# Second context attention: keys and values in three fp32r products, values stored twice with every other head zero, and one more division on ScalarE

**Profile.** The page is one execution under the profiler, slowest core; times in us unless marked ns, Lnnn a source line. Parts: engine busy times, 40 slices in busy tenths (PEclk is TensorE's granted clock), DMA queues, the critical chain, the costliest instruction groups (busy, mean ns, idle before and its releaser), DMA issues.

```text
span 556.8 us, 12725 instructions
## 1 busy us (share of the span) xinstructions
PE 506.0 (91%) x5050; PEld 428.5 (77%) x5050; DVE 418.4 (75%) x1166; ACT 288.7 (52%) x588; POOL 116.9 (21%) x130
## 2 busy tenths in 40 slices
PE   5889999889899986999899999996899979999997
PEld 4668877677674865778778677775889879999897
DVE  3789899969775578546797699997896986874653
ACT  3257766351326875485342476772435245955650
POOL 0128653600010000000000399994000000000000
PEclk9979999599799997988999999999999999999999
DMA  8960000000020000400000910000020002242001
GB/s 266 417 256 3 3 2 2 2 2 0 1 77 1 1 2 1 98 1 1 2 2 1 374 80 1 2 2 1 2 78 1 2 2 77 77 152 77 0 2 39
DMA packets 8395, 29.36 MB, mean 53 GB/s; under 512 B 1808, under 2 KB 3472, under 8 KB 6032
## 3 DMA queue, kind: packets, MB, share of 16 engines
q1 hardware_dynamic: 8336, 28.55, 14.2%
HBM read 28.02 MB, written 0.52 MB: 51 GB/s over the span
## 4 chain that ended last, share of the span: by engine, by line
PE 67%; DVE 20%; ACT 6%; issue 3%; DMA 2%; SPq 1%; DVEq 0%; ACTq 0%
PE psum L568 23%; PE psum L549 14%; PE psum L610 7%; DVE RC L1583 5%; PE psum L596 4%; PE psum L580 3%; PE psum L630 3%; PE psum L713 3%; PE psum L559 2%; DMA RA<-in_q_w 2%; ACT RC L1122 2%; PE psum L662 1%; PE psum L540 1%; PE psum L727 1%; DVE PR L2007 1%
## 5 line engine op out<-in xcount | busy, mean ns | idle before, releaser
L1122 ACT ACTIVATE RC<-BIG,nbias 128x2048 bf16<-128x2048 uint16 x31 | 62.0, 2000 | 20.5 <-DVE nbias L1531 17.5
L1583 DVE TENSOR_SCALAR RC<-BIG,cand 128x2048 bf16<-128x2048 uint16 x93 | 70.6, 814 | 0.0
L580 PEld LDWEIGHTS psum<-onesb,RC 128*128 128x128 bf16 x1488 | 43.5, 97 | 14.5 <-issue 7.4
L580 PE MATMUL psum<-onesb,RC 128*128 128x1 bf16 x1488 | 45.8, 164 | 5.7 <-DVE RC L1583 4.0
L2193 POOL TENSOR_SCALAR PR<-PR,rinv 128x256 f32<-128x256 f32 x48 | 46.8, 988 | 11.6 <-DVE rinv L1740 11.5
L2165 POOL TENSOR_SCALAR PR<-PR,rinv 128x256 f32<-128x256 f32 x32 | 36.8, 1167 | 35.4 <-DVE rinv L1685 35.4
L1142 ACT ACTIVATE PR<-PR,nmx 128x256 f32<-128x256 f32 x64 | 32.0, 500 | 19.4 <-DVE nmx L1731 19.3
L549 PE MATMUL psum<-FT,RC 128*128 128x256 f32 x128 | 31.6, 401 | 3.6 <-DVE RC L1630 2.2
L549 PE MATMUL psum<-FT,RA 128*128 128x256 f32 x112 | 29.7, 419 | 3.4 <-ACT FT L1111 3.4
L1104 ACT ACTIVATE lnv<-mv,eps 128x2 f32<-128x2 f32 x20 | 5.8, 292 | 50.3 <-DVE mv L1436 47.0
L549 PE MATMUL psum<-CTX,RA 128*128 128x256 f32 x128 | 31.8, 394 | 0.0
(11 more groups left out here) (278 smaller groups left out, 1254.9 us busy)
## 6 DMA issues: line engine op xcount, KB each, us to landing
RA<-in_fw SPq DMA_DIRECT2D x8, 1024.0 KB, 4.9
RC<-in_ffn_w SPq DMA_DIRECT2D x2, 1024.0 KB, 11.6
RA<-in_lin_w SPq DMA_DIRECT2D x2, 1024.0 KB, 18.4
CTX<-in_ctx SPq DMA_DIRECT2D x1, 1792.0 KB, 16.2
rows<-in_rows SPq DMA_DIRECT2D x1, 1674.0 KB, 6.9
RB<-in_mask SPq DMA_DIRECT2D x2, 512.0 KB, 6.2
RC<-in_eq_w SPq DMA_DIRECT2D x1, 1024.0 KB, 4.8
RC<-in_ek_w SPq DMA_DIRECT2D x1, 1024.0 KB, 6.9
```

Of the source, the lines that this page charges most:

```text
L580: ins = pe.matmul(ps[:, q:q + 1], smask[:, q, i * P:(i + 1) * P], onesb[:], start=(i == 0), stop=(i == 15))
L1122: act.activation(smask[:, 0, :], KEY[:, 0, :], ACT.Sign, bias=nbias[:], accum_out=signs[:])\
L1583: dve.tensor_scalar(smask[:, q, :], key(q, phase), cand[:, q:q + 1], None, ALU.is_lt)\
```

**Starting point.**

| | before |
|---|---|
| time, median of 3 runs | 566.52 us (563.92 to 567.34) |
| the profiled execution's own time | 558.63 us |
| its span | 556.8 us |
| mean granted TensorE clock | 0.963 |
| busy share: TensorE matmul / weight load | 91% / 77% |
| busy share: VectorE, ScalarE, GpSimd | 75%, 52%, 21% |
| chain that ended last: TensorE, VectorE, ScalarE | 67%, 20%, 6% |

**Reference program.**

```python
def _L1_xattn_ref(query, key, value, mask, Wq, bq, Wk, bk, Wv, bv, Wo, bo):
    N_HEADS, D_K = 16, 16                      # 256 units
    q = jnp.einsum('bsd,hdk->bhsk', query, Wq) + bq[None, :, None, :]
    k = jnp.einsum('bsd,hdk->bhsk', key, Wk) + bk[None, :, None, :]
    v = jnp.einsum('bsd,hdk->bhsk', value, Wv) + bv[None, :, None, :]
    scores = jnp.einsum('bhqk,bhmk->bhqm', q, k) / jnp.sqrt(D_K)
    scores = jnp.where(mask == 0.0, -1000000000.0, scores)
    attn = jax.nn.softmax(scores, axis=-1)
    h = jnp.einsum('bhqm,bhmk->bhqk', attn, v)
    h = h.transpose(0, 2, 1, 3).reshape(query.shape[0], query.shape[1], 256)
    return h @ Wo + bo

x = x + _L0_xattn_ref(_layernorm(x), ctx_1024, ...)        # first context attention, feed-forward
x = x + _L0_attn_ref(_layernorm(x), ...)                   # retention
x = x + _L0_ffn_ref(_layernorm(x), ...)                    # weights changed by a search for thresholds
x = x + _L1_xattn_ref(_layernorm(x), ctx_1024, ctx_1024, mask_Bx1xSxS2_ff1, ...)
x = x + _L1_attn_ref(_layernorm(x), ...)                   # causal attention
x = x + _L1_ffn_ref(_layernorm(x), ...)                    # eight experts, two chosen
```

**Modification.** The keys and values of the second context attention are projected from a high part (rounded to fp32r) and a low part (the rest) of both the context and the weights, in three products of high with high, high with low and low with high. ScalarE makes the high parts and GpSimd the low parts, around the end of the search; GpSimd also clears the new store of values, and the experts' weights are loaded only after the last values are made, because the context's high part lies where they go. The values are stored twice, in one copy with the odd heads zero and in the other with the even heads zero, so that the product sums both heads of a pair in PSUM into 64 columns; VectorE then adds only the bias. ScalarE divides the second pair in three of the four groups instead of two. The core of the diff:

```diff
@@ -298,15 +298,15 @@
                 one("CTX", 2, NB * SK),
-                one("KQV", 4096))
+                one("KQV", 4096),
+                one("RA", 7168))
     with ExitStack() as earlier:
-        FV, FK, BIG, RB, RC, CTX, KQV = region(earlier, "", F32)
-    FVr, FKr, BIGr, RBr, RCr, CTXr, KQVr = region(ctx, "_r", F32R)
+        FV, FK, BIG, RB, RC, CTX, KQV, RA = region(earlier, "", F32)
+    FVr, FKr, BIGr, RBr, RCr, CTXr, KQVr, RAr = region(ctx, "_r", F32R)
     X = sb("X", [P, NT, D])
...
     FT = sb("FT", [P, 2, T])
-    RA = sb("RA", [P, 7168])
     PR = sb("PR", [P, 4, 512])
@@ -370,7 +370,8 @@
     QD = KQV[:, 2048:2560].rearrange("p (b c h n) -> p b c h n", b=2, c=2, h=2)
-    QP = KQV[:, 2048:2560].rearrange("p (b c g n) -> p b c g n", b=2, c=2, g=2)
+    QP = KQV[:, 1024:1536].rearrange("p (b c g n) -> p b c g n", b=2, c=2, g=2)
+    d_values = KQV[:, 2048:4096].rearrange("p (b g c n) -> p b g c n", b=2, g=2, c=2)
     a_wv, a_so, a_wq, a_wk, a_wcv, a_mo = (part(RA, 512 * i, 2, 256) for i in range(6))
@@ -379,8 +380,11 @@
     c_w2 = [part(RC, 2048, 8, 256), part(RC, 6144, 8, 256)]
-    d_wq, d_wk, d_wv, d_wo = (part(RA, 512 * i, 2, 256) for i in range(4))
+    d_wq, d_raw_wk, d_raw_wv, d_wo = (part(RA, 512 * i, 2, 256) for i in range(4))
     d_mask = part(RB, 0, NB, SK)
+    d_ctx = [part(RAr, 2048, 2, NB * SK), CTXr]
+    d_kv_raw, d_kv = RA[:, 512:1536], [RAr[:, 6144:7168], RAr[:, 512:1536]]
+    d_wk, d_wv = ([part(w, 512 * i, 2, 256) for w in d_kv] for i in range(2))
@@ -513,6 +517,7 @@
             load(e_raw[i], name, A[name].rearrange("p k n -> p (k n)"))
+        finished(sp, ("dV", NB - 1))
         for e in range(NE):
@@ -596,6 +601,26 @@
             ins.then_inc(filled((p + "V", i)), 1)
+
+        def split_keys(i):
+            pe.wait_ge(S("d_w_low"), 1)
+            pe.wait_ge(S("d_ctx_low"), 1 + i // 2)
+            ps = claim(pe, ("dK", i)).rearrange("p (c n) -> p c n", c=2)
+            tok = slice(i * SK, (i + 1) * SK)
+            for c in range(2):
+                for k in range(2):
+                    ins = split_matmul(ps[:, c, :], lambda a: d_wk[a][:, k, c * P:(c + 1) * P],
+                                       lambda b: d_ctx[b][:, k, tok], k == 0, k == 1)
+            ins.then_inc(filled(("dK", i)), 1)
+
+        def split_values(i):
+            ps = claim(pe, ("dV", i)).rearrange("p (c n) -> p c n", c=2)
+            for kt in range(2):
+                tok = slice(i * SK + kt * P, i * SK + (kt + 1) * P)
+                for k in range(2):
+                    ins = split_matmul(ps[:, kt, :], lambda a: d_ctx[a][:, k, tok],
+                                       lambda b: d_wv[b][:, k, :], k == 0, k == 1)
+            ins.then_inc(filled(("dV", i)), 1)
@@ -697,8 +722,8 @@
                     pe.wait_ge(S("d_scaled"), 4 * b + s + 1)
-                    if s > s0:
-                        pe.wait_ge(S("d_scaled_act"), 2 * b + s // 2 + 1)
+                    if s > 0:
+                        pe.wait_ge(S("d_scaled_act"), 3 * b + s)
                     turned_probs(("dPT", b, s), PR[:, s, :])
@@ -721,13 +746,14 @@
                 for c in range(2):
-                    for kc in range(2):
+                    for n, (kc, g) in enumerate(((0, 0), (0, 1), (1, 0), (1, 1))):
                         for s in range(4):
                             j = 4 * c + s
-                            ins = pe.matmul(ps[32 * s:32 * s + 32, c * P:(c + 1) * P],
-                                            VB[:, b % 2, kc, 32 * j:32 * j + 32],
-                                            d_turned[b % 2][:, s, c * 256 + kc * P:c * 256 + (kc + 1) * P],
-                                            start=(kc == 0), stop=(kc == 1))
+                            at = c * 256 + kc * P + g * SQ
+                            ins = pe.matmul(ps[32 * s:32 * s + 32, c * SQ:(c + 1) * SQ],
+                                            d_values[:, b % 2, g, kc, 32 * j:32 * j + 32],
+                                            d_turned[b % 2][:, s, at:at + SQ],
+                                            start=(n == 0), stop=(n == 3))
                 ins.then_inc(filled(("dO", b)), 1)
@@ -737,11 +763,11 @@
                     if s0 == 0 and i + 1 < NB:
-                        keys("d", d_wk, i + 1)
+                        split_keys(i + 1)
                     if s0 == 0 and i > 1:
...
                     if s0 == 2 and i < NB:
-                        values("d", d_wv, i)
+                        split_values(i)
@@ -909,10 +935,10 @@
         ffn_out("c1", "c2", 1, 1, 4, c_hid[1], c_w2[1], [(1, 4)], lambda: d_turned_input(0))
-        loaded("xq_w", "xk_w", "xv_w")
+        loaded("xq_w")
         written(pe, ("dT", 0))
         fm(("dq", 0), d_wq, 0, FT, half[0])
-        keys("d", d_wk, 0)
+        split_keys(0)
         d_turned_input(1)
@@ -1136,6 +1162,17 @@

+        def values_by_parity(b):
+            if b >= 2:
+                finished(act, ("dO", b - 2))
+            else:
+                act.wait_ge(S("d_zeros"), 1)
+            ps = finished(act, ("dV", b)).rearrange("p (m g n) -> p m g n", g=2, n=16)
+            for g in range(2):
+                dst = d_values[:, b % 2, g].rearrange("p c (m g n) -> p (c m) g n", g=2, n=16)
+                ins = act.activation(dst[:, :, g, :], ps[:, :, g, :], ACT.Copy)
+            ins.then_inc(taken(("dV", b)), 1)
+
         def exponentials(b, n_s, s, src, r):
@@ -1192,7 +1229,8 @@
                     if s == 3:
-                        values_of("d", b)
+                        values_by_parity(b)
+                        scale_last(b, 2)
                         scale_last(b, 3)
@@ -1313,11 +1351,22 @@
         search()
+        def high_context(i):
+            tok = slice(i * 2 * SK, (i + 1) * 2 * SK)
+            act.activation(d_ctx[0][:, :, tok], CTX[:, :, tok], ACT.Copy).then_inc(S("d_ctx_high"), 1)
+
         act.activation(warm[:], eps[:], ACT.Gelu_apprx_tanh)
+        act.wait_ge(S("ld_xk_w"), 16)
+        act.wait_ge(S("ld_xv_w"), 16)
+        act.activation(d_kv[0], d_kv_raw, ACT.Copy).then_inc(S("d_w_high"), 1)
+        high_context(0)
+        high_context(1)
         act.wait_ge(S("b1_perturbed"), 1)
...
                 gelu(1, h, f)
+                if h == 0 and f % 2:
+                    high_context(2 + f // 2)
         act.preload_act_table_set(TABLE)
@@ -1419,7 +1468,7 @@
         parts = [0]
-        scratch = KQV[:, 2048:4096]
+        scratch = KQV[:, 0:2048]
@@ -1649,24 +1698,11 @@

-        def attended_first(b):
-            ps = finished(dve, ("aO", b))[:, 0:2 * SQ].rearrange("p (c n) -> p c n", c=2)
-            bias = cols[:, COL_AT["cv_b"]:COL_AT["cv_b"] + 2]
+        def attended(p, b, vb):
+            ps = finished(dve, (p + "O", b))[:, 0:2 * SQ].rearrange("p (c n) -> p c n", c=2)
+            bias = cols[:, COL_AT[vb]:COL_AT[vb] + 2]
             dve.tensor_tensor(FT[:, :, b * SQ:(b + 1) * SQ], ps, each(bias, SQ), ALU.add)\
-               .then_inc(taken(("aO", b)), 1)
-
-        def attended(p, b, even, vb):
-            ps = finished(dve, (p + "O", b)).rearrange("p (c g n) -> p c g n", c=4, g=2)
-            tok = slice(b * SQ, (b + 1) * SQ)
-
-            for c in range(2):
-                ins = dve.tensor_scalar(FT[:, c, tok], ps[:, c, 0, :], hmask[:, even:even + 1], col(vb, c),
-                                        ALU.mult, ALU.add)
-            link(ins)
-            ins = dve.scalar_tensor_tensor(out=FT[:, :, tok], in0=ps[:, 0:2, 1, :],
-                                           scalar=hmask[:, even + 1:even + 2], in1=FT[:, :, tok],
-                                           op0=ALU.mult, op1=ALU.add)
-            ins.then_inc(taken((p + "O", b)), 1)
+               .then_inc(taken((p + "O", b)), 1)
@@ -2188,7 +2224,7 @@
                 pool.wait_ge(S("d_rinv"), 4 * b + s + 1)
-                for pr in range(2 - s % 2):
+                for pr in range(1 if s else 2):
                     at = PR[:, s, pr * 256:(pr + 1) * 256]
@@ -2224,6 +2260,15 @@
                     .then_inc(S("b_qk"), 1)
+        written(pool, ("bwo", 1))
+        pool.memset(d_values, 0.0).then_inc(S("d_zeros"), 1)
+        pool.wait_ge(S("d_w_high"), 1)
+        pool.tensor_tensor(d_kv[1], d_kv_raw, d_kv[0], ALU.subtract).then_inc(S("d_w_low"), 1)
+        for i in range(4):
+            pool.wait_ge(S("d_ctx_high"), i + 1)
+            tok = slice(i * 2 * SK, (i + 1) * 2 * SK)
+            pool.tensor_tensor(d_ctx[1][:, :, tok], CTX[:, :, tok], d_ctx[0][:, :, tok], ALU.subtract)\
+                .then_inc(S("d_ctx_low"), 1)
         second_attention()
```

More of the change, by code:

```diff
@@ L504, in _ @@
         load(d_wq, "xq_w")
-        load(d_wk, "xk_w")
-        load(d_wv, "xv_w")
+        load(d_raw_wk, "xk_w")
+        load(d_raw_wv, "xv_w")
         load(d_wo, "xo_w")
@@ L1708, in first_attention @@
                         normalise(0, Y, Z, norms[0], "a_z2", "ln2_g", "ln2_b")
-                        attended_first(i - 1)
```

(5 more changed lines are left out.)

**Outcome.** The kernel now needs 1.2% more time.

| | before | after |
|---|---|---|
| time, median | 565.22 us (558.92 to 567.34, 4 runs) | 569.03 us (568.72 to 571.62, 4 runs) |
| ratio to before, 95% interval | | 1.012 (1.0067 to 1.0172) |
| the profiled execution's own time / its span | 558.63 / 556.8 us | 568.89 / 567.1 us |
| mean granted TensorE clock | 0.963 | 0.943 |
| busy share: TensorE, VectorE, ScalarE, GpSimd | 91%, 75%, 52%, 21% | 90%, 75%, 52%, 22% |

What follows compares the result with a forecast made beforehand. Mid-attention, TensorE was taken to bound the kernel (busy all 17.00 us), with VectorE close at 16.68 us, so both must become shorter. The sum was 566.5 - 2.5 - 1.5 + 0.5 = 563.0 us, range 558.5 to 568.5.

Steps and rivals of the forecast that it cites:

- TensorE's saving: Second context attention: sixteen projections save 3.7 us, the product with the values loses 1.2 us, net 2.5 us saved.
- The three products: Key and value projections: twelve fp32r matmuls take 1.50 us instead of 1.73 for four fp32 ones, saving 3.7 us over sixteen.
- The product with the values: Second attention: twice as many matmuls, each half as wide, take 1.16 us instead of 1.01, a loss of 1.2 us.
- VectorE's lighter tail: After the attention's last scores, where VectorE sets the pace: one addition replaces three operations, saving some 1.5 us.
- The parts' disturbance: Beside the search's end and feed-forward: five GpSimd subtractions, some 12.7 us, fall where GpSimd is idle and cost 0.5 us.
- the slowing of VectorE: Slower case: GpSimd's subtractions and clearing slow VectorE's search and changed weights while TensorE waits for them; about 571 us.
- the clearing of the values: Slower case: GpSimd's clearing, with the subtractions, slows VectorE during its search and changed weights; about 571 us in all.
- a delay by ScalarE's added work: Slower case, second attention: ScalarE's added work delays the loop from exponentials to turned probabilities; about 571 us in all.
- slower by over 1%: Whole kernel: outcome given chance 0.11, against 0.58 for within 1% and 0.31 for faster by over 1%.
- The added work of ScalarE: Second attention: ScalarE takes one division per batch from GpSimd and has room; no term in the sum.

**Why the prediction was wrong.**

The main cause: five subtractions on GpSimd, which make the low parts of the weights and the context, hold up VectorE between the search's end and the second attention, where TensorE waits for the weights that VectorE changes. That stretch, from the start of the search's last comparison to the attention's first scores, grew from 44.40 to 56.19 us. With the parts made and nothing reading them it is 56.21 us. With GpSimd's subtractions taken out and all of TensorE's new matmuls kept (plain copies on ScalarE stand for the low parts, so the true low parts are left out) it is 44.40 us, and that kernel took 560.81 us, 1.0% less than the kernel before (interval 0.7 to 1.4%). Against these 11.8 us stand 4.2 us that the attention gains: +7.6 us, and 1.2% (6.8 us, interval 3.8 to 9.7) was measured.

The prediction was 563.0 us, with this sum: TensorE saves 2.5 us, VectorE's tail 1.5 us, and the parts made ahead disturb by 0.5 us.

- **TensorE's saving: right in kind, put too low.** The three products were put at 1.50 us per projection instead of 1.73, from matmuls of the same size in a later block; they took 1.43. The product with the values was put at 1.16 us instead of 1.01, from the first attention; it took 1.03. By the measured prices TensorE saves 4.6 us over all sixteen projections (16 x 0.30 - 8 x 0.02) and not 2.5. Putting the fp32 projections back showed that 3.0 us of it shortened the attention. The chain of the changed kernel goes through VectorE and ScalarE from 328.4 to 340.4 us, at the attention's start, where that of the kernel before stays on TensorE, so not all that TensorE saves need shorten the time there; how much is lost this way was not tried.
- **VectorE's lighter tail: right in kind.** One addition of 0.27 us replaced three operations of 0.33 to 0.35. With the fp32 projections put back and all else of the change kept, the attention was 1.2 us shorter than before, 1.1 of it behind the fifth product with the values, where 1.5 was said. Together the attention was to gain 4.0 us and gained 4.2 (70.73 to 66.52); that the sum came out so near is in part luck, since one term was too low and the other too high.
- **The parts' disturbance: the step that failed.** The sentence was that they "fall beside the search's end and the feed-forward, where GpSimd is idle", and cost 0.5 us. Their length was right, 12.7 us said and 12.2 measured (2.36 + 4.64 + 2.69 + 2.51). For the 0.5 us the prediction gave no reason, and they cost 11.8 us. It was GpSimd's idleness that was looked at, and not what VectorE does meanwhile. Five VectorE operations, three of them of 0.17 us, did not end before a subtraction did, and took 10.2 us more than usual. With that the 58 matmuls of the feed-forward's second product, which need the changed weights, began 33.1 us after the start of the last comparison instead of 23.3, 9.8 us later. They took 14.47 us instead of 12.52: they began after TensorE had stood idle, at a granted clock of 0.63, near the lower of its two levels of 2.4 and 1.2 GHz, instead of 1.00. The prediction named the slowing of VectorE as a way to a slower kernel, at about 571 us, together with the clearing of the values and a delay by ScalarE's added work, and gave 0.11 to slower by over 1%. The subtractions were enough; the other two cost nothing that the runs show.
- **The added work of ScalarE: rightly left out.** With ScalarE making twice as many parts the stretch is still 44.40 us.

The trace of the kernel before had the evidence. Its timeline around 198 us, where GpSimd adds for the retention:

```profile
198.25 1.27 POOL L2225 TENSOR_TENSOR FK<-FK,Z 128x512 f32<-128x512 f32 x1 [4.65 <-DVE Z L1837]
...
198.68 0.16 DVE L1520 TENSOR_TENSOR fewer<-psum,kleft 128x8 f32<-128x8 f32 x1
198.87 0.67 DVE L1526 SCALAR_TENSOR_TENSOR cand<-fewer,cur 128x8 f32<-128x8 f32 x1
```

The operation that takes 0.17 us elsewhere takes 0.67 there, and ends at 199.54 us, when GpSimd's addition ends (199.52). The Trainium skill states it in "SBUF — State Buffer" (§ Terms, and § SBUF: two separate sides): VectorE and GpSimd share one pair of SBUF ports, which goes to whichever starts first for the whole instruction, while the other fully blocks; on VectorE's side it concerns operations in a 2-port mode or with two SBUF inputs (the latter only against a GpSimd operation that reads SBUF). The traces agree as far as they show it: the held operations all work from SBUF (2.04 to 2.72 us), and one with an input in PSUM ran its 0.17 us at 275.74 us inside the first subtraction. Three of the five held operations have two inputs in SBUF; whether the other two ran in a 2-port mode no run shows.

Moving the subtractions behind VectorE's changing of the weights was no way out: 572.26 us, with four additions that took 1.67 us before now at 7.95. In neither of the two places had VectorE ten microseconds to spare.

Open is the spread of single executions: the kernel before ran between 558.3 and 568.4 us, and the stretch up to the last comparison, which the kernels share, lasted 268.74 to 276.34 us. The two kernels without the parts both show 268.74 us, the five that make parts or copies 271.15 and more, in one execution each, though the parts are made only behind this stretch; whether that is chance was not tried. The granted clock differs there (0.90 before and 0.80 after, from 196 to 230 us); what decides it was not tried either.

**What to carry to other kernels.**

Before giving GpSimd work in a stretch where it is idle, look at what VectorE does there: if VectorE is on the chain with operations on SBUF, most of GpSimd's time can come out of VectorE's (10.2 us for 12.2 us of subtractions, 3.5 for 5.6 us of copies). An engine that stalls on this shows no idle time in the profile but a tiny operation with a long duration; compare an operation's shortest and longest times. And a wait put into TensorE's path can cost more than its length: here the 58 matmuls behind it began at a lower granted clock and took 2.0 us more.

**What the runs showed of the hardware.**

- The holding-up counts by operations as they meet: each of GpSimd's five subtractions (2.3 to 2.7 us) made one VectorE operation last 2.04 to 2.72 us, also where VectorE's own needs 0.17 us. GpSimd's copies with one input (1.0 to 1.3 us) do it as well: the five operations beside them lasted 0.70 to 1.41 us.
- It goes both ways. In the kernel before, GpSimd's division of 256 columns, 0.99 us on average, took 1.90 beside an addition with two SBUF inputs on VectorE:

```profile
320.87 1.20 DVE L1765 TENSOR_TENSOR X<-X,rows 128x1024 f32<-128x1024 f32 x1
320.96 1.90 POOL L2193 TENSOR_SCALAR PR<-PR,rinv 128x256 f32<-128x256 f32 x1
```

- In the attention GpSimd was busy for 15.07 of 17 us beside VectorE's 16.65, and the additions of the mask, VectorE's largest group there, which read PSUM, took 481 ns on average. That is no more than the 0.48 us of the first one in the kernel before, at 314.24 us, when GpSimd's first division was yet to start; so no holding-up of these shows.
